# Retention keys taken from the normalised rows, with the biases folded into the q and v weights

### Which function is being tuned?

```python
    def _L0_attn_ref(x, Wqkv, bqkv):
        ...
        qkv = x @ Wqkv + bqkv
        q, k, v = jnp.split(qkv, 3, axis=-1)
        i = jnp.arange(sl, dtype=jnp.float32)
        M = jnp.where(i[:, None] >= i[None, :], jnp.power(jnp.float32(ALPHA), i[:, None] - i[None, :]), 0.0)
        scores = jnp.einsum('bqd,bkd->bqk', q, k) / jnp.sqrt(jnp.float32(d))
        out = jnp.einsum('bqk,bkd->bqd', scores * M, v)
        return out
    ...
    h = h + _L0_attn_ref(_layernorm(h, axis=-1), L0_attn_Wqkv, L0_attn_bqkv)
    h = h + _L0_ffn_ref(_layernorm(h, axis=-1), L0_ffn_Wr, L0_ffn_br, L0_ffn_W1, L0_ffn_b1, L0_ffn_W2, L0_ffn_b2)
```

### What does the change do?

Because a normalised row sums to zero, adding 1 to every number of it (`onef`) lets a weight carry a bias: each folded weight column gets its bias divided by 64 and loses its own mean, so that row + 1 times the folded weight is the old product plus bias. The key weight is multiplied into the query weight once, at set-up (`wfold`, `wfT`), so the keys of scores and state are the normalised rows plus 1 themselves: `hnT` for scores, `ktok`, copied from `hn`, for the state. q needs one matmul with the combined weight and no bias at eviction. v is made token by token, with `hnT` as the stationary operand; no k or v is transposed. The states of the two images, the diagonal blocks of the 128 x 128 product, are made one by one and stacked as a 128 x 64 block; one VectorE instruction updates both. The attention output of the second image goes to bank `ps_v`, and the residual is added in two instructions. Set-up gains the folding.

```diff
-        hT, hnT, hn2T, qT, kT, vT, ktok, vtok = (work[:, n, :] for n in range(8))
+        hT, hnT, hn2T, qT = (work[:, n, :] for n in range(4))
+        ktok, vtok = (work[:, n, :] for n in range(6, 8))
...
-        state = sb("state", [P, 2 * STEPS, P])
-        state0 = sb("state0", [P, P])
+        state = sb("state", [P, 2 * STEPS, C])
+        state0 = sb("state0", [P, C])
...
+            pe.matmul(ps_v[:, 0:3 * C], avg[0:C, :], wq[0:C, :, 0:C], start=True, stop=True).then_inc(fold_mm, 1)
...
+            pe.wait_ge(fold, 3)
+            for n in range(2):
+                m = pe.transpose(ps_v[0:C, n * P:(n + 1) * P], wfold[:, n, :], ident)
+            m.then_inc(fold_mm, 1)
...
+            pe.wait_ge(fold, 4)
+            pe.matmul(ps_v[:, 2 * P:2 * P + C], wfT[:, 0:P], wfT[:, P:P + C], start=True, stop=True
+                      ).then_inc(fold_mm, 1)
...
-            def kv(g):
+            def values(g):
                 pe.wait_ge(s_hnT, g + 1)
 
                 if later(g):
-                    pe.wait_ge(s_am, 2 * g)
                     pe.wait_ge(s_vtok, g)
-                for n, bank, done in ((1, ps_k, s_kmm), (2, ps_v, s_vmm)):
-                    pe.matmul(bank[:, :], wq[:, n, :], hnT[:], start=True, stop=True).then_inc(done, 1)
+                    pe.wait_ge(s_h2, g)
+                for s in range(STEPS):
+                    m = pe.matmul(ps_v[:, s * P:(s + 1) * P], hnT[:, s * P:(s + 1) * P], wq[:, 2, :],
+                                  start=True, stop=True)
+                m.then_inc(s_vmm, 1)
 
             def q(g):
 
...
                     pe.wait_ge(s_logit, g - 1)
                 pe.matmul(ps_q[:, :], wq[:, 0, :], hnT[:], start=True, stop=True).then_inc(s_qmm, 1)
 
-            def turn_kv(g):
-                pe.wait_ge(s_v, g + 1)
-                for s in range(STEPS):
-                    m = pe.transpose(ps_v[:, s * P:(s + 1) * P], vT[:, s * P:(s + 1) * P], ident)
-                m.then_inc(s_vturn, 1)
-                pe.wait_ge(s_k, g + 1)
-                pe.wait_ge(s_h, min_groups(g, 2))
-                for s in range(STEPS):
-                    m = pe.transpose(ps_tok[:, s * P:(s + 1) * P], kT[:, s * P:(s + 1) * P], ident)
-                m.then_inc(s_kturn, 1)
-
             def scores(g):
                 pe.wait_ge(s_q, g + 1)
+                if later(g):
+                    pe.wait_ge(s_am, 2 * g)
                 for s in range(STEPS):
                     for b, bank in ((0, ps_q), (1, ps_k)):
-                        m = pe.matmul(bank[:, s * P:(s + 1) * P], kT[b * C:(b + 1) * C, s * P:(s + 1) * P],
+                        m = pe.matmul(bank[:, s * P:(s + 1) * P], hnT[b * C:(b + 1) * C, s * P:(s + 1) * P],
                                       qT[b * C:(b + 1) * C, s * P:(s + 1) * P], start=True, stop=True)
                         if s == STEPS - 1:
                             m.then_inc(s_score, 1)
...
                 if not isinstance(g, int) or g >= 2:
                     pe.wait_ge(s_pos, POS * (g - 2) + 1)
                 for s in range(STEPS):
-                    m = pe.matmul(ps_p[:, s * P:(s + 1) * P], ktok[:, s * P:(s + 1) * P],
-                                  vtok[:, s * P:(s + 1) * P], start=True, stop=True)
-                m.then_inc(s_pmm, 1)
+                    for b in range(2):
+                        cols = slice(s * P + b * C, s * P + (b + 1) * C)
+                        m = pe.matmul(ps_p[b * C:(b + 1) * C, s * C:(s + 1) * C], ktok[:, cols], vtok[:, cols],
+                                      start=True, stop=True)
+                        if s == STEPS - 1:
+                            m.then_inc(s_pmm, 1)
 
             def attend(g):
...
+                for b, bank in ((0, ps_o), (1, ps_v)):
+                    for s in range(STEPS):
+                        c0 = s * P
+                        pe.matmul(bank[:, s * C:(s + 1) * C], am[:, b, c0:c0 + P],
+                                  vtok[:, c0 + b * C:c0 + (b + 1) * C], start=s == 0, stop=False,
+                                  skip_group_check=True)
+                pe.wait_ge(s_state, STEPS * g + STEPS - 1)
                 for s in range(STEPS):
                     c0 = s * P
-                    for b in range(2):
-                        pe.matmul(ps_o[:, c0 + b * C:c0 + (b + 1) * C], am[:, b, c0:c0 + P],
-                                  vtok[:, c0 + b * C:c0 + (b + 1) * C], start=s == 0 and b == 0, stop=False,
-                                  skip_group_check=True)
-                pe.wait_ge(s_state, 2 * STEPS * g + 2 * (STEPS - 1))
-                for s in range(STEPS):
-                    c0 = s * P
-                    m = pe.matmul(ps_o[:, c0:c0 + P], qT[:, c0:c0 + P], state_at(g, s), start=False,
-                                  stop=s == STEPS - 1, skip_group_check=True)
-                m.then_inc(s_omm, 1)
+                    for b, bank in ((0, ps_o), (1, ps_v)):
+                        d = slice(b * C, (b + 1) * C)
+                        m = pe.matmul(bank[:, s * C:(s + 1) * C], qT[d, c0:c0 + P], state_at(g, s)[d, :],
+                                      start=False, stop=s == STEPS - 1, skip_group_check=True)
+                        if s == STEPS - 1:
+                            m.then_inc(s_omm, 1)
...
             def turn_h(g):
                 pe.wait_ge(s_hT, g + 1)
 
-                if not isinstance(g, int) or g >= 2:
-                    pe.wait_ge(s_ktok, g - 1)
+                if later(g):
+                    pe.wait_ge(s_h, g)
...
-            pipeline((0, taps), (1, kv), (0, turn_h), (1, q), (1, turn_kv),
+            pipeline((0, taps), (1, values), (0, turn_h), (1, q),
                      (1, scores), (3, ranks), (2, turn_hn2), (1, products),
                      (2, router), (1, attend), (0, turn_hn))
...
+            v.wait_ge(fold_mm, 1)
+            v.scalar_tensor_tensor(offset[:], bqr[:], 1.0 / C, ps_v[:, 0:3 * C], ALU.mult, ALU.subtract
+                                   ).then_inc(fold, 1)
+            v.wait_ge(fold, 1)
+            for b in range(2):
+                d = slice(b * C, (b + 1) * C)
+                v.tensor_tensor(wfold[d], wq[d, :, d], offset[d].rearrange("p (n c) -> p n c", n=3), ALU.add
+                                ).then_inc(fold, 1)
...
+            v.wait_ge(fold_mm, 2)
+            v.tensor_copy(wfT[:], ps_v[0:C, 0:2 * P]).then_inc(fold, 1)
...
+            v.tensor_scalar(state0[:], ps_k[:, 0:C], ALPHA / DECAY, None, ALU.mult).then_inc(cls_step, 1)
+            v.wait_ge(fold_mm, 3)
             for b in range(2):
                 d = slice(b * C, (b + 1) * C)
-                v.tensor_scalar(state0[d, d], ps_k[d, d], ALPHA / DECAY, None, ALU.mult
-                                ).then_inc(cls_step, 1)
+                v.tensor_copy(wq[d, 0, d], ps_v[d, 2 * P:2 * P + C]).then_inc(fold, 1)
+                v.tensor_copy(wq[d, 2, d], wfold[d, 2, :]).then_inc(fold, 1)
...
             def states(lo, hi):
 
                 def add(g):
-                    v.wait_ge(s_pmm, g + 1)
+                    v.wait_ge(s_pmm, 2 * (g + 1))
 
                     if later(g):
-                        v.wait_ge(s_omm, g)
+                        v.wait_ge(s_omm, 2 * g)
                     for s in range(lo, hi):
-                        v.wait_ge(s_state, 2 * STEPS * g + 2 * s)
-                        for b in range(2):
-                            d = slice(b * C, (b + 1) * C)
-                            v.scalar_tensor_tensor(state_at(g, s + 1, last=True)[d, d], state_at(g, s)[d, d], DECAY,
-                                                   ps_p[d, s * P + b * C:s * P + (b + 1) * C], ALU.mult, ALU.add
-                                                   ).then_inc(s_state, 1)
+                        v.wait_ge(s_state, STEPS * g + s)
+                        v.scalar_tensor_tensor(state_at(g, s + 1, last=True), state_at(g, s), DECAY,
+                                               ps_p[:, s * C:(s + 1) * C], ALU.mult, ALU.add).then_inc(s_state, 1)
                 return add
...
             def residual(g):
-                v.wait_ge(s_omm, g + 1)
-                part = h2[:, home(g)]
-                v.scalar_tensor_tensor(part, ps_o[:, :].rearrange("p (t c) -> p t c", c=C),
-                                       kc[:, K_QDEC:K_QDEC + 1], part, ALU.mult, ALU.add).then_inc(s_h2, 1)
+                v.wait_ge(s_omm, 2 * (g + 1))
+                for b, bank in ((0, ps_o), (1, ps_v)):
+                    part = h2[:, home(g), b::2, :]
+                    m = v.scalar_tensor_tensor(part, bank[:, 0:STEPS * C].rearrange("p (s c) -> p s c", c=C),
+                                               kc[:, K_QDEC:K_QDEC + 1], part, ALU.mult, ALU.add)
+                m.then_inc(s_h2, 1)
...
                 act.wait_ge(s_turn1, g + 1)
                 if later(g):
                     act.wait_ge(s_vmm, g)
-                act.copy(hnT[:], ps_turn[:, :]).then_inc(s_hnT, 1)
-
```

(117 more changed lines are left out.)

### What did one profiled run look like?

One profiled execution on the slowest core, in us unless ns is written; L12 is line 12 of the kernel. 1 busy time (PEld: TensorE's weight loads), 2 busy tenths in 40 slices (PEclk: granted clock), 3 DMA queues, 4 the chain that ended last, 5 costly groups with the idle time before them and its releaser, 6 DMA issues.

```text
span 851.3 us, 17962 instructions
## 1 busy us (share of the span) xinstructions
PE 721.6 (85%) x4714; PEld 489.6 (58%) x4714; DVE 622.3 (73%) x2363; ACT 449.9 (53%) x1558; POOL 465.6 (55%) x462
## 2 busy tenths in 40 slices
PE   1799999999999975489988887778879999999940
PEld 1356766667766655235765555555447777777620
DVE  4348999999999987814777678888537778777720
ACT  3456655666655552006987757676126555555510
POOL 0000444555444455640777777666617777777775
PEclk9899999999999997598999989999889999999975
DMA  7199990000000000122333323331032232233200
GB/s 264 75 341 174 189 143 15 18 19 18 19 15 15 16 18 18 32 58 47 83 81 84 79 69 76 70 72 35 8 104 63 75 77 74 73 77 84 77 20 0
DMA packets 88878, 61.24 MB, mean 72 GB/s; under 512 B 39369, under 2 KB 81268, under 8 KB 88548
## 3 DMA queue, kind: packets, MB, share of 16 engines
q1 hardware_dynamic: 71506, 41.96, 23.0%
q0 software_dynamic: 14656, 17.92, 7.1%
q10 hardware_dynamic: 2642, 0.52, 0.3%
HBM read 30.33 MB, written 33.24 MB: 75 GB/s over the span
## 4 chain that ended last, share of the span: by engine, by line
PE 51%; DVE 22%; issue 8%; POOL 7%; DVEq 6%; ACTq 2%; DMA 2%; ACT 1%; SPq 1%; POOLq 0%
PE ps_conv L607 10%; PE ps_turn L747 8%; POOL out L573 6%; DVE img L1318 4%; PE ps_q L784 3%; PE ps_k L784 3%; DVE img L1325 3%; DVEq L1310 3%; PE ps_o L694 2%; PE ps_q L669 2%; DVE img L1271 2%; DVE img L1274 2%; PE ps_p L681 2%; PE ps_conv L610 2%; DVE img L1268 2%
## 5 line engine op out<-in xcount | busy, mean ns | idle before, releaser
L548 POOL DMA_INDIRECT slot_rows<-rows,posi x128 | 143.7, 1122 | 199.5 <-DVE rows L996 163.4
L747 PE MATMUL ps_turn<-kc 128*128 128x512 f32 x416 | 219.4, 628 | 13.0 <-DMA second_rows<-img,ydst 5.7
L564 POOL DMA_INDIRECT second_rows<-img,ydst x160 | 159.3, 995 | 89.2 <-issue 45.4
L1318 DVE SCALAR_TENSOR_TENSOR img<-b2s,img 64x64 f32<-64x64 f32 (+1 forms) x544 | 147.8, 282 | 62.8 <-issue 31.5
L573 POOL DMA_INDIRECT out<-img,ydst x160 | 156.4, 978 | 66.9 <-issue 45.4
L1528 ACT COPY work<-wall 128x192 f32 x216 | 58.7, 348 | 75.3 <-issue 55.9
L747 PEld LDWEIGHTS ps_turn<-kc 128*128 128x128 f32 x416 | 70.2, 201 | 40.4 <-issue 35.8
L1412 ACT ACTIVATE norms<-norms 128x64 f32<-128x64 f32 x256 | 61.6, 244 | 60.1 <-DVE norms L1031 60.1
L607 PE MATMUL ps_conv<-img,wtap 128*128 128x512 f32 x192 | 88.8, 613 | 0.5 <-DVE ctop L901 0.5
L607 PEld LDWEIGHTS ps_conv<-img,wtap 128*128 128x128 f32 x192 | 36.8, 199 | 41.3 <-issue 41.3
L1490 ACT ACTIVATE img<-img 128x64 f32<-128x64 f32 x160 | 56.8, 427 | 0.0
(11 more groups left out here) (238 smaller groups left out, 1451.9 us busy)
## 6 DMA issues: line engine op xcount, KB each, us to landing
second_rows<-empty SPq DMA_DIRECT2D x1, 10800.0 KB, 85.4
img<-second_rows SPq DMA_DIRECT2D x40, 270.0 KB
wall<-experts SPq DMA_DIRECT2D x1, 6144.0 KB, 19.3
wall<-x SPq DMA_DIRECT2D x8, 512.0 KB, 9.7
img<-slot_rows SPq DMA_DIRECT2D x96, 35.5 KB
second_rows<-img,ydst POOLq DMA_INDIRECT x160, 2.4
out<-img,ydst POOLq DMA_INDIRECT x160
img<-slot_rows SPq DMA_DIRECT2D x128, 17.8 KB
```

The lines of the kernel that those rows point to most:

```text
L548: nc.gpsimd.indirect_dma_start(slots, bass.IndirectOffsetOnAxis(posi[home(g)][:, t:t + 1], 0), rows[home(g)][:, t, :], None).then_inc(s_se ...
L564: nc.gpsimd.indirect_dma_start(slots1, bass.IndirectOffsetOnAxis(ydst[r][:, k:k + 1], 0), xin[r][:, k, :], None, bounds_check=last_slot, o ...
L747: pe.matmul(ps_turn[:, :], ident, kc[:, 0:W], start=True, stop=True)
L1318: m = v.scalar_tensor_tensor(acc, b2s[half, bass.ds(e, C)], weight(block_)[half], acc, ALU.mult, ALU.add)
```

### How fast was the old version?

| | before |
|---|---|
| time, median of 3 runs | 854.15 us |
| time of the profiled execution | 853.02 us |
| its span | 851.3 us |
| TensorE busy | 721.6 us (85%), 4714 matmul records |
| VectorE busy | 622.3 us (73%) |
| ScalarE busy | 449.9 us (53%) |
| GpSimd busy | 465.6 us (55%) |
| mean granted TensorE clock | 0.94 |

### Faster or slower?

The edit saved 1.7% of the run time.

The changed kernel takes 838.74 us (median of 4 runs, 837.41 to 840.67) against 853.88 us for the kernel before (4 runs beside it). The ratio is 0.9825, with a 95% interval of 0.9804 to 0.9846. The profiled execution took 837.41 us, with a span of 835.7 us and a mean granted TensorE clock of 0.941, where it was 0.940 before; from 130 to 260 us it was 1.00 in both.

| stretch of the profiled executions | before, us | after, us | difference |
|---|---|---|---|
| start to the first taps | 21.32 | 22.51 | +1.19 |
| five turns, to the taps of the sixth group | 86.99 | 83.12 | -3.87 |
| nine steady turns, to the taps of the fifteenth | 162.85 | 155.54 | -7.31 |
| the turn in which full experts get spare slots | 20.75 | 18.07 | -2.68 |
| drain: from there to the last slots of VectorE | 62.76 | 59.46 | -3.30 |

What follows compares the result with a forecast made beforehand. The prediction took the 16-group pipeline, filled by TensorE and VectorE at 18.06 us a turn, as the bound. 854.15 - 10.5 (some 15 turns of 0.7 us) + 0.5 (folding) = 844 us, range 833 to 852 us.

Steps and rivals of the forecast that it cites:

- VectorE's 0.7 us a turn: State updates ahead of the scaling: four at 1.1 us replace eight at 1.92, 0.8 us less, residual 0.1 us more.
- the 17.3 us that the prediction named: Pipeline turn: predicted to fall from 18.06 us to about 17.3 us, TensorE with its waits included.
- Products and state matmuls taken as even: TensorE in the pipeline: split products and state matmuls were claimed to cost the same as before, no gain or loss.
- TensorE's 1.74 us, of which 1.1 were to be given back: TensorE per turn: loses key product and transposes, 1.74 us; about 1.1 us returns as idle waits for evictions.
- The forecast of 17.3 us for TensorE: TensorE in a pipeline turn: with its waits, it was to fall to about 17.3 us too.
- The way to a slower kernel: Scores wait for q's eviction behind v's and h's on ScalarE; turn grows 0.3 us, about 860 us; slower chance 0.13.
- The sum: Whole kernel: 10.5 us saved over some 15 full turns, less 0.5 us for folding.
- Set-up cost: Folding at set-up: mostly fits under the load of the images, charged 0.5 us.

### Why was the prediction right, and where its steps were off?

**The main cause.** In the kernel before, TensorE and VectorE both filled the turn of 18.09 us (129.45 and 125.18 of 130 us busy). The change took work from both, and only both together shorten it to 17.28 us and bring the kernel to 838.74 us. With VectorE's updates put back as eight half-height instructions the turn was 18.02 us and the kernel took 847.02 us; with TensorE's lost product and transposes put back as idle work it was 17.67 us and 847.73 us; with both put back it was 18.15 us and 855.61 us (the median of ten between 848.09 and 859.43), the time of before. In the first of these the chain of waits lay on VectorE (126.59 of 130 us busy), in the second on TensorE (129.77 of 130). In the time, either part alone kept about half of the gain.

**VectorE's 0.7 us a turn: right.** The prediction counted 1.1 us for four dependent updates in place of 1.92 for eight, and 0.1 us more for the residual in two instructions. The trace shows 2 x 0.47 = 0.94 us. The two residual instructions hold VectorE for 0.79 us in place of 0.67, and with eight updates put back the turn was 18.02 us with the residual in two instructions and 17.89 with it in one. The path held too: the updates stand ahead of the scaling that releases the next turn, and what they delay shows at ScalarE, whose eviction of the convolution starts 1.53 to 1.66 us behind the start of the convolution's last matmul record in the four kernels with eight updates and 1.14 in the three with four. The turn fell by 0.81 us, to the 17.3 us that the prediction named. The Trainium skill, "Perfetto Trace Analysis", section "Optimizing Scalar/DVE Operations", says that an instruction of VectorE carries a fixed cost and that fewer, larger operations can help where the engine is saturated. The trace agrees: a 64 x 64 update and a 128 x 64 update both take 0.22 us (medians of 128 and of 64).

**Products and state matmuls taken as even: the first step that failed.** The four 128-column products took 1.13 us; made as eight of 64 columns, whose outputs lie on different halves of the partitions, they take 0.69. The router's matmuls behind them take 1.12 us in place of 0.89, so some 0.2 us are left. The state matmuls, with the masked ones ahead of them, came out even as predicted: 2.71 us before and 2.77 with the stacked states. With the stacked states alone on the kernel before, TensorE set the turn, and it fell from 18.09 to 17.66 us. These 0.2 us are half of that; 0.17 more are time that the transposes of h no longer wait for ScalarE's eviction of the convolution, so a part of VectorE's saving reached TensorE through ScalarE.

**TensorE's 1.74 us, of which 1.1 were to be given back: the right mechanism, a smaller rest.** The waits came where the prediction put them: the chain after the change runs through the eviction of the convolution and that of q, and scores begin 253.54 - 250.61 = 2.93 us after the former begins, where it was 263.30 - 260.21 = 3.09. With the product and the transposes put back the turn was 17.67 us, so their removal is worth 17.67 - 17.28 = 0.39 us a turn in the changed kernel, not 0.64, and some 1.35 us are given back. TensorE's idle time in the two waits is only 0.39 + 0.68 = 1.07 us, the estimated 1.1. But from the start of the values to the start of h's transposes, and from the start of q to that of the scores, it takes 1.45 + 1.70 us, where it takes 0.89 + 0.86 with the work put back, so 1.40 us are given back between starts. The forecast of 17.3 us for TensorE held with some luck: this term gave 0.25 us less than forecast, and the products and the eased wait of h's transposes, put at nothing, gave 0.2 and 0.17. The way to a slower kernel, scores held up by q's eviction so long that the turn grows, didn't come about: TensorE waits there, but in time that it no longer needs.

**The sum was too small.** The prediction reckoned 15 turns of 0.7 us, 10.5 us. The 15 turns gave 3.87 + 7.31 + 2.68 = 13.86 us. The turn in which full experts are given spare slots puts extra VectorE work ahead of the state updates, for which TensorE's state matmuls wait. It was 2.66 us longer than a steady one before and is 0.79 us longer after the change, for two reasons. The masked matmuls with that wait behind them took 1.5 to 1.6 us longer than in a steady turn in the four kernels with eight updates and 0.8 to 0.9 in the three with four. And before, the state matmuls behind the wait met the lower clock (0.50 from 289.0 to 292.4 us): from their start to the next taps 2.72 us passed in place of 1.63 in a steady turn, 1.1 us that no term of the sum held. The drain gave 3.30 us that the sum didn't hold. Set-up cost 1.19 us, not 0.5: the two profiled kernels without the folding began their taps at 21.2 to 21.3 us, the five with it at 22.5 to 23.2. Together -13.86 - 3.30 + 1.19 = -15.97 us, with 0.4 us back in the expert passes.

**Open.** What shortened the drain was not taken apart. It took 62.76 us before and 59.46 after, at a mean granted clock of 0.80 and 0.79; in the five kernels with a part of the change put back or left out it lay between 60.9 and 64.0 us, at 0.72 to 0.78; whether the clock lengthened those is not shown. The kernel with the states put back as a 128 x 128 block, 8.3 us faster than the one before in the medians, is 5.7 us faster in the profiled executions: the turns up to the drain give 4.9 us and the drain 0.3, set-up takes 1.6 back, and 2.1 us lie behind the last slots, where the change has no part. The profiled executions differ there by up to 3.6 us, so a few microseconds of a single profile are not to be read as an effect.

### What carries over to other kernels?

When two engines each fill a stage, as here with 129.45 and 125.18 of 130 us, the saving on one is worth no more than the distance to the other's limit; price the cut on both and take the smaller fall. Put each part back alone and read the chain: the engine that it lies on names the limit that is left. A stage's own records can shrink without the line shrinking as much, so count to the start of the stage behind the next. Look at the granted clock of an odd, longer turn before explaining it: two equal means can hide a fall that one kernel met and the other didn't.

### What did the runs show of the hardware?

Splitting a matmul in two halves paid on the output side and not on the input side. Eight fp32 products with outputs on alternate halves of the partitions (128 x 64 stationary, 64 columns) took 0.69 us, where four of twice the width and columns took 1.13; with the router's matmuls behind them it was 1.81 us in place of 2.02. The eight state matmuls with 64 input partitions each, again of 64 columns for 128, ran from 212.69 to 213.73 us in the kernel with the stacked states alone, 1.04 us, where the four of before took 0.95. The Trainium skill's "TensorE: Matmul & The Clock Gate", section "Part 3: Packing small matmuls — row/col tiling", has small matmuls run at the same time when they use different row or column groups. The trace agrees for the products, with the numbers above; the state matmuls started in pairs within 0.01 us of each other, but the four pairs together took no less time than the four whole ones.

The wait of 1.43 us in which the granted clock fell to 0.50 does not settle the fall by itself. With a wait of 1.37 us in the same turn, in the kernel with the states put back, the clock stayed at 1.00. With one of 0.72 us it stayed at 1.00 in the changed kernel and fell to 0.50 at 287.9 us, behind that wait, in the kernel with TensorE's work put back.
